# Gated and hard attention layers merged into one program, with last-step outputs, normalisation and Q/K/V projections run chunk by chunk

## What was changed

The three layer programs become one, so nothing waits for the gated program's end. The weights of Q, K and V are loaded and split at the gated layer's start. In the last step the hidden and output parts of a finished chunk are put between the gate products of chunks 2 and 3, and the output tiles are normalised four at a time (a Newton inverse root on VectorE takes the place of ScalarE's root). After the gates of chunk 3 the projections run by chunk of 512 nodes; V in pieces between. Q and K parts of one chunk are stored to DRAM (1 MB) and come back by 16 DMAs that put the four copies in place; the 16 VectorE copies go. Scores of heads 0 to 3 wait for those heads' DMAs of all chunks, heads 4 to 7 for theirs. The order of the attention units is the same.

```diff
-def mean_and_gated_layers(c, S):
+def mean_gated_and_hard_layers(c, S):
 # tensor, gated layer
         with pe.Fori(0, STEPS - 1) as s:
-            step(s, True)
-        step(STEPS - 1, False)
-        hidden(2, 0)
-        hidden(2, 1)
-        output(0)
-        output(1)
-        output(2)
+            step(s)
...
+        gates(last, 2, {0: lambda: hidden(0, 0), 1: lambda: hidden(0, 1), 2: lambda: output(0),
+                        3: lambda: hidden(1, 0), 4: lambda: hidden(1, 1), 5: lambda: output(1)})
+        def turns_after(j, g):
+            pe.wait_ge(t_made, FT * (j + 1))
+            stream.turns(pe, g)
+
+        gates(last, 3, {1: lambda: hidden(2, 0), 2: lambda: hidden(2, 1), 3: lambda: turns_after(2, 0),
+                        4: lambda: output(2), 5: lambda: stream.turns(pe, 1)})
+        pe.wait_ge(gate_read, GT * NC * STEPS + 3)
+        hard.query_key(pe, 0)
         hidden(3, 0)
         hidden(3, 1)
+        turns_after(3, 2)
+        pe.wait_ge(y_made, 12)
+        hard.value(pe, range(0, 8))
+        pe.wait_ge(hard.v_low, 8)
         output(3)
+        pe.wait_ge(y_made, NT)
+        hard.value(pe, range(8, 12))
+        hard.query_key(pe, 1)
+        stream.turns(pe, 3)
+        hard.query_key(pe, 2)
+        hard.query_key(pe, 3)
+        hard.value(pe, range(12, 16))
 # vector, gated layer
+        update_state(last, 3)
+        stream.lows(dve, 2)
+        hard.query_key_low(dve, 0)
         hidden_low(3)
+        stream.keeps(dve, 2, 1)
+        hard.value_low(dve, range(0, 8))
         output(3)
+        stream.stats(dve, 3, x_made)
+        stream.lows(dve, 3)
+        hard.value_low(dve, range(8, 12))
+        hard.query_key_low(dve, 1)
...
 # hard attention
+    def query_key(pe, j):
...
+        for half in range(2):
+            for m in range(2):
+                n = 4 * j + 2 * half + m
+                if n >= 3:
+                    pe.wait_ge(k_low if (n - 3) % 2 else q_low, (n - 3) // 2 + 1)
                 f = 0
                 for k in range(FT):
                     for a, b in PARTS3:
...
+    def sync(sp):
+        for j in range(NC):
+            sp.wait_ge(q_low, 2 * (j + 1))
+            sp.wait_ge(k_low, 2 * (j + 1))
+            cols = slice(j * CH, (j + 1) * CH)
+            sp.dma_start(flat_dram[:, :, :, :, cols].rearrange("a m b p n -> p (a m b) n"),
+                         flat[j % 2].rearrange("p a m b n -> p (a m b) n")).then_inc(flat_stored[j], 16)
+            sp.wait_ge(flat_stored[j], 16)
+            for half in range(2):
+                for m, (dst, parts) in enumerate(zip((qs, ks), STACK)):
+                    for g in range(4):
+                        sp.dma_start(dst[HD * g:HD * (g + 1), 4 * half:4 * half + 4, cols],
+                                     flat_dram[half, m, parts[g], :, cols].rearrange("(h p) n -> p h n", p=HD)
+                                     ).then_inc(stacked[half], 16)
...
+        def first(k):
+            if k < 2:
+                pe.wait_ge(stacked[k], 16 * 8 * NC)
...
-                nc.vector.tensor_copy((ks if m else qs)[HD * h:HD * (h + 1), 4 * half + h, :],
-                                      flat[HD * h:HD * (h + 1), m, half, STACK[m][h], :]).then_inc(copied, 1)
```

More of the change, by code:

```diff
@@ L1432, in step @@
                     next_sums(s, j + 1)
[L1433 to L1448, removed]
+                gates(s, j, {g: (lambda h=h: turn(s, *h)) for g, h in TURNS[j].items()})
+            passes(x_low, CB * NC * (s + 1))
+            passes(sp_kept, 2 * (NC * s + 3) + 1)
+            sums_of(0, list(range(0, 10)))
+            turn(s, 3, 0)
+            sums_of(0, [10, 11])
+            turn(s, 3, 1)
+            sums_of(0, [12, 13])
+            passes(sp_kept, 2 * NC * (s + 1) + 1)
+            sums_of(0, [14, 15])
         def hidden(j, g):
@@ L1455, in hidden @@
                 pe.wait_ge(t_made, FT * (j - 1) + g + 1)
+            elif g:
+                pe.wait_ge(x_low, CB * NC * STEPS)
+            if g and j == 3:
+                pe.wait_ge(stream.kept_dve, 4)
             n = 0
@@ L1510, in low_parts, with update_reset @@
                                                ).then_inc(x_low, 1)
-        def update(s, j, between=None):
+        def update_reset(s, j):
             at = FT * (NC * s + j)
@@ L1549, in step @@
                     low_parts(s, j + 1)
-                update(s, j, hidden_early if not more and j == NC - 1 else None)
-            if more:
-                low_parts(s + 1, 0)
+                update_reset(s, j)
+                update_state(s, j)
+            low_parts(s + 1, 0)
         def hidden_low(j):
@@ L1576, in vector @@
         low_parts(0, 0)
+        hard.prepare_vector(dve)
         with dve.Fori(0, STEPS - 1) as s:
-            step(s, True)
-        step(STEPS - 1, False)
-        output(0)
+            step(s)
+        for j in range(NC - 1):
+            low_parts(last, j + 1)
+            update_reset(last, j)
+            if j < 2:
+                update_state(last, j)
+        stream.begin(dve)
+        hidden_low(0)
+        output(0)
+        stream.stats(dve, 0, x_made)
+        hidden_low(1)
+        output(1)
+        update_state(last, 2)
+        stream.lows(dve, 0)
+        update_reset(last, 3)
+        stream.stats(dve, 1, x_made)
+        stream.lows(dve, 1)
         hidden_low(2)
-        output(1)
+        stream.keeps(dve, 0, 1)
         output(2)
+        stream.keeps(dve, 1, 1)
+        stream.stats(dve, 2, x_made)
+        update_state(last, 3)
+        stream.lows(dve, 2)
+        hard.query_key_low(dve, 0)
         hidden_low(3)
+        stream.keeps(dve, 2, 1)
+        hard.value_low(dve, range(0, 8))
         output(3)
+        stream.stats(dve, 3, x_made)
+        stream.lows(dve, 3)
+        hard.value_low(dve, range(8, 12))
+        hard.query_key_low(dve, 1)
+        stream.keeps(dve, 3, 1)
+        hard.query_key_low(dve, 2)
+        hard.query_key_low(dve, 3)
+        hard.value_low(dve, range(12, 16))
     def scalar(act):
@@ L1635, in step @@
                     high_parts(s, j + 1)
[L1636 to L1645, removed]
+                update(s, j, after={g: (lambda h=h: keep(s, *h)) for g, h in TURNS[j].items()})
@@ L1710, in hard_attention_layer @@
-def hard_attention_layer(c, S):
+            step(s)
+        high_parts(last, 1)
+        update(last, 0)
+        high_parts(last, 2)
+        update(last, 1)
+        high_parts(last, 3)
+        update(last, 2, lambda: hidden_both(1), {0: lambda: hidden(0, 0), 1: lambda: hidden_last(0)},
+               lambda: stream.highs(act, 0))
+        update(last, 3, lambda: highs_and_keeps(1), {1: lambda: hidden(2, 0), 2: lambda: hidden_last(2),
+                                                     3: lambda: stream.keeps(act, 0, 0)},
+               lambda: stream.highs(act, 2))
@@ L1717, in hard_attention_layer @@
+        hard.query_key_high(act, 0)
+        hidden_both(3)
+        stream.keeps(act, 2, 0)
+        hard.value_high(act, range(0, 8))
+        stream.highs(act, 3)
+        hard.value_high(act, range(8, 12))
+        hard.query_key_high(act, 1)
+        stream.keeps(act, 3, 0)
+        hard.query_key_high(act, 2)
+        hard.query_key_high(act, 3)
+        hard.value_high(act, range(12, 16))
+    return sync, tensor, vector, scalar
+def hard_attention_layer(c, S, after):
     nc, dram = c.nc, c.dram
@@ new lines, in prepare_vector @@
+    def prepare_vector(dve):
+        link = Chain(dve, chain)
+        dve.wait_ge(w_loaded, 16 * 8)
+        split.vector(dve)
+        link(nc.vector.tensor_scalar(k_bias, w32[:, 3 * FT * D:3 * FT * D + 1], split.scale, STATE_SCALE * DOWN,
+                                     ALU.mult, ALU.mult))
+        link(nc.vector.tensor_scalar(back, split.plain, 1.0 / (H * STATE_SCALE * DOWN), None, ALU.mult))
+        link(nc.vector.tensor_scalar(sq, split.scale, STATE_SCALE * DOWN, None, ALU.mult))
+        link(nc.vector.tensor_scalar(bias, be, sq, sq, ALU.mult, ALU.mult))
+        dve.sem_inc(consts, 1)
@@ L1827, in _ @@
-            pe.wait_ge(k_full, 2 * NC)
-            pe.wait_ge(stacked, 16 * 48)
-            pe.wait_ge(copied, 16)
-            pe.wait_ge(v_low, NT)
-            pe.wait_ge(v_high, NT)
-            def score(i, k, half):
-                n = 16 * i + k
-                if not (isinstance(i, int) and n == 0):
-                    pe.wait_ge(maxed, 2 * (n - 1) + half + 1)
-                for q in range(2):
-                    col = HALF * half + CH * q
-                    mm = nc.tensor.matmul(c.psum[:, 2 * half + q, :],
-                                          qs[:, k % H, bass.ds((2 * i + k // H) * P, P)],
-                                          ks[:, k % H, col:col + CH], start=True, stop=True)
-                mm.then_inc(scored, 1)
@@ L1844, in take @@
-            def take(i, k):
-                n = 16 * i + k
-                h, u = k % H, (k // H) % 2
-                pe.wait_ge(turned_kept, n + 1)
```

(307 more changed lines are left out.)

363 lines of the change are left out of this document (101 added, 262 removed).

## The program it belongs to

```python
h = jnp.maximum(_layernorm(x), 0.0)
# gated layer: 5 steps, then two dense layers
for _ in range(5):
    a = jnp.concatenate([Af @ (state @ in_W.T + in_b), Af.T @ (state @ out_W.T + out_b), state], axis=-1)
    r = sigmoid(a @ r_W.T + r_b); z = sigmoid(a @ z_W.T + z_b)
    h_hat = tanh(concatenate([a[:, :512], r * state], -1) @ h_W.T + h_b)
    state = (1.0 - z) * state + z * h_hat
x = x + tanh(state @ o1_W.T + o1_b) @ o2_W.T + o2_b
h = jnp.maximum(_layernorm(x), 0.0)
# hard attention: 8 heads of 32
Q, K, V = (split_heads(h @ W.T) for W in (WQ, WK, WV))
attn = einsum('hqd,hkd->hqk', Q, K) * SCALING + (Q @ we.T + be)
attn = softmax(where(adj > 0, attn, -inf), -1)
hard = (attn == max(attn, -1)) / 8
x = x + merge_heads(einsum('hqk,hkd->hqd', hard, V))
```

## Where the time went without the edit

| | |
|---|---|
| median of the runs | 2080.38 us (2079.23 to 2080.53) |
| profiled execution, its span | 2079.8 us, 2078.0 us |
| PE, DVE, ACT, POOL busy over the span | 87%, 50%, 42%, 17% |
| busy from 1600 to 1720 us: PE, DVE, ACT | 77.9, 89.9, 51.1 of 120 us |
| granted TensorE clock, 1600 to 1640, 1640 to 1680, 1680 to 1720 us | 0.86, 0.67, 0.84 |

### Profiler output for the unedited kernel

The page is one execution under the profiler, slowest core; times in us unless marked ns, Lnnn a source line. Parts: engine busy times, 40 slices in busy tenths (PEclk is TensorE's granted clock), DMA queues, the critical chain, the costliest instruction groups (busy, mean ns, idle before and its releaser), DMA issues. The chain is left out here.

```text
span 2078.0 us, 35269 instructions
## 1 busy us (share of the span) xinstructions
PE 1812.7 (87%) x14464; PEld 996.9 (48%) x14464; DVE 1028.8 (50%) x1783; ACT 869.0 (42%) x897; POOL 349.2 (17%) x81
## 2 busy tenths in 40 slices
PE   5369999699999999999999999999999477777776
PEld 4249898355444444444444444444444234444444
DVE  5779987846122212221222112221223879999997
ACT  5639984411111311132112211221113348888887
POOL 2000000000000000000000000000000008999996
PEclk9579999799999999999999999999999689999999
DMA  8411110001000000000000000000000050000000
GB/s 308 168 76 43 44 43 3 24 0 71 1 1 1 1 1 1 1 1 1 1 1 1 1 1 1 1 1 1 1 1 0 16 122 4 9 5 5 8 5 8
DMA packets 17264, 50.74 MB, mean 24 GB/s; under 512 B 3688, under 2 KB 11496, under 8 KB 13800
## 3 DMA queue, kind: packets, MB, share of 16 engines
q1 hardware_dynamic: 17136, 48.85, 7.0%
HBM read 36.91 MB, written 5.64 MB: 20 GB/s over the span
## 5 line engine op out<-in xcount | busy, mean ns | idle before, releaser
L988 PE MATMUL psum<-arena 128*128 128x512 fp8e4 x2816 | 614.8, 380 | 8.1 <-DVE arena L1508 7.5
L1394 PE MATMUL psum<-arena 128*128 128x512 f16 x2160 | 487.0, 380 | 0.0
L988 PEld LDWEIGHTS psum<-arena 128*128 128x128 f16 x2816 | 274.9, 98 | 339.3 <-issue 11.7
L1949 DVE CUSTOM_DVE_ANT_0 arena<-psum,arena 128x1024 f32<-128x1024 f32 x256 | 313.4, 1252 | 29.1 <-issue 23.1
L1394 PEld LDWEIGHTS psum<-arena 128*128 128x128 f16 x2160 | 201.5, 98 | 253.7 <-issue 27.1
L1996 POOL TENSOR_SCALAR arena<-arena 128x2048 uint8<-128x2048 f32 x48 | 260.8, 5440 | 90.5 <-DVE arena L1949 90.4
L1508 DVE SCALAR_TENSOR_TENSOR arena<-psum,arena 128x512 f16<-128x512 f32 x80 | 55.3, 692 | 436.2 <-ACT arena L1595 436.2
L481 POOL PARTITION_ALL_REDUCE scales<-scales x5 | 1.8, 359 | 1556.9 <-DVE scales L463 1556.9
L1604 ACT ACTIVATE arena<-psum,arena,scales 128x512 f32<-128x512 f32 x120 | 93.3, 777 | 368.6 <-PE psum L1394 368.6
L1839 PE MATMUL psum<-arena 128*128 128x512 f16 x512 | 154.8, 390 | 94.1 <-DVE arena L1949 89.3
L689 PE MATMUL psum<-arena 128*128 128x132 f16 x2048 | 190.3, 221 | 13.4 <-DVE arena L802 7.3
(11 more groups left out here) (205 smaller groups left out, 1682.2 us busy)
## 6 DMA issues: line engine op xcount, KB each, us to landing
arena<-in_adj_dram SPq DMA_DIRECT2D x16, 1024.0 KB, 6.8
arena<-s_rows_dram SPq DMA_DIRECT2D x8, 1024.0 KB, 4.9
arena<-arena SPq DMA_DIRECT2D x48, 128.0 KB, 2.3
parts_dram<-arena SPq DMA_DIRECT2D x1, 3392.0 KB, 9.5
arena<-parts_dram SPq DMA_DIRECT2D x1, 3392.0 KB, 10.8
arena<-in_L_WgT_dram SPq DMA_DIRECT2D x1, 2304.0 KB, 14.8
arena<-in_x_dram SPq DMA_DIRECT2D x1, 2048.0 KB, 10.5
out_dram<-arena SPq DMA_DIRECT2D x16, 128.0 KB, 1.7
```

The source lines that it names most:

```text
L988: mm = nc.tensor.matmul(c.psum[:, bank, :], values[:, j, k * P:(k + 1) * P], moving[b // FT][:, j, chunk * CH:(chunk + 1) * CH], start=(j ...
L1394: mm = nc.tensor.matmul(bank, mp[b][:, k, g * P:(g + 1) * P], mov, start=False, stop=(last and n == total))
L1949: nc.vector.tensor_tensor_reduce(scores[:, k % 4, at], c.psum[:, 2 * half:2 * half + 2, :].rearrange("p b n -> p (b n)"), mask[:, (k // H) ...
```

## Forecast, written ahead of the run

Bound: the 101 us from last gate product to first score product, no engine full. Gates end 1622, plus 44 us chain, plus about 36 us DMA: scores near 1702, then 373 us of attention; 2077 us predicted, range 2058 to 2097.

## Measured

Run time went up by 0.51%.

The changed kernel takes 2090.3 us (median of five runs, 2089.6 to 2091.87) against 2080.38 us before: a ratio of 1.0051, 95% interval 1.0037 to 1.0066. It is 9.9 us slower, where 3 us faster was forecast. The profiled execution spans 2088.0 us, against 2078.0 us before.

A forecast was written before the change was run, and what follows sets the result against it.

The forecast's parts named there:

- the time moves with the start of the scores: Attention units after the first score product keep their 373 us, so kernel time follows when scores start, forecast near 1702 us.
- the DMA rounds of chunks 1 to 3 set it: After Q/K of chunk 1 is ready near 1666 us, three rounds of store, wait and loads set the scores' start.
- Moves its end to about 1622 us: Output, hidden and transpose work (10.6, 2.8, 4.3 us) put ahead delays the last gate product's end from 1603.9 us.
- I estimate the chain at 44 us: Ordered work from the last gate product to Q/K of chunk 1, hand-overs included, making chunk 1 ready near 1666 us.
- 12.3 us a chunk: Q/K through DRAM: 1 MB store about 4.9 us, a wait, sixteen loads 7.4 us; three chunks about 36 us.
- The other side that I named: Stacking in 1 KB pieces no faster than old moves, 17 us a chunk, scores near 1717; slower by over 0.2%: 0.35.
- The likeliest case: Scores start near 1702 us, some 3 us earlier, for 2077 us; faster by over 0.2% had chance 0.43.

## Review

### Why the prediction was wrong

The kernel became 9.9 us slower (2090.3 us against 2080.38 us), while 2077 us was forecast. The main cause is the path of Q and K through DRAM: 1 MB stored, a wait, then 2 MB loaded, per chunk, on one queue, with three of the four rounds starting only after chunk 1 is ready at 1677 us. The projections were done at 1693.4 us, 10.5 us earlier than the 1703.9 us of before, but the scores started at 1718.28 us, after 25.76 us in which TensorE waited for the DMA. With all the loads carrying chunk 0's data and without the stores of chunks 2 and 3, so that the loads were over before the projections were, the kernel took 2072.2 us, 18.1 us less. With the Q/K products of chunks 1 and 2 merely put ahead of the value products, and the same work and DMAs, it took 2077.6 us, 12.7 us less. With the stores issued by ScalarE, so that none stood behind loads, it took 2084.7 us, only 5.6 us less: the greater part of the wait is that so much is left to move after chunk 1 is ready, the lesser part the order of stores and loads.

Point by point:

- That the time moves with the start of the scores, and that the DMA rounds of chunks 1 to 3 set it, held: the score start moved by +13.4 us, the time by +9.9 us. Of the difference 3.4 us of the span came back in the attention units, which I had taken as unchanged (373 us; 369.7 measured).
- "Moves its end to about 1622 us" for the last gate product: it was 1626.6. I had added the busy times of the work put in front (17.7 us) and no waits. One wait of 4.53 us was there: TensorE needed a copy by VectorE of transposed tiles, and in VectorE's order it stood behind low parts that waited for ScalarE. Behind that wait the granted clock was 0.64, and twelve gate products took 4.26 us instead of 2.76. With the copy put first the last gate product ended at 1620.1 us, earlier than forecast, and the kernel took 2086.1 us, 4.2 us less.
- "I estimate the chain at 44 us" from the last gate product to Q/K of chunk 1: it took 50.6, the largest miss. TensorE was busy for 30.9 of them, so waits and hand-overs took 19.7 us, where 44 us leave 13. The trace shows 5.78 us of TensorE waiting in Q/K of chunk 0, where the low parts stood behind normalisation and state update on VectorE, and 6.76 us in the values, where they stood behind the normalisation of the last tiles.
- "12.3 us a chunk", 36 us in all, for the store and loads of chunks 1 to 3: it was 14 us a chunk and 41.1 us. I had counted sixteen loads at their issue time, 7.4 us. They do issue in 7.42 us, but move at 234 GB/s, which for 2 MB is 9 us; so a backlog stood in the queue, and the stores of chunks 2 and 3 landed 6.8 and 6.4 us after their issue, not 4.9. The store of chunk 1 took 5.9 us with no load ahead of it: its data moved at some 345 GB/s for about 3.2 us, then 12 to 25 GB/s went on for 1.5 us. What held that tail back is not shown.

So the chain of steps was the right one and three of its terms were too small, by 4.6, 6.6 and 5.1 us, together 16.3 us on the score start. The first and the third were taken from busy and issue times, without the waits between engines and the backlog in the queue; the second had an allowance for hand-overs, but one taken from no row, and too small. The other side that I named, in which loads in 1 KB pieces need 17 us a chunk and the kernel 2092 us, came near the time partly by luck: a chunk took 14 us, the DMA made 5 of the 16 us, and waits on VectorE most of the rest. The likeliest case should have lain nearer to it, as a chain with little slack adds up every hand-over that was overlooked.

### What to carry to other kernels

When work is overlapped by chunks, ask when the first chunk of the last serial resource is ready, not when the last one is: here Q/K of chunk 1 stood behind values and outputs that were needed only later, and moving it and Q/K of chunk 2 ahead was worth 12.7 us of a 2090 us kernel without any less work. A store and a load back that replace moves inside SBUF must be priced at the rate at which the loads land, with the backlog that they leave to the next store, and not at their issue rate. Where several in-order engines hand tiles to each other, add the waits behind unrelated work in each engine's order, since a sum of busy times leaves them out.

### What the runs showed of the hardware that was not expected

The loads of 128 KB, in pieces of 1 KB to 32 partitions, settled at some 234 GB/s, while the store of 1 MB from all 128 partitions ran at up to 392 GB/s in the same queue. The DMA view of the kernel after, from 1704.9 to 1719 us in 40 equal slices (first row the busy share in tenths, second GB/s), shows the tail of chunk 2's loads, the store of chunk 3, a gap until its wait was over, and chunk 3's loads:

```profile
DMA  9999999999999995100005777978999999979899
GB/s 233 235 235 235 224 233 235 250 334 366 381 392 386 383 328 198 49 6 0 0 6 134 195 192 195 317 253 221 256 288 227 206 264 250 218 186 183 192 276 267
```

The DMA engines are as busy at 234 GB/s as at 390, so a busy share near 1 didn't mean that they moved all they can. The Trainium skill ("DMA: Bandwidth & Descriptors", Bandwidth) gives 341 GB/s for a 1 MB load to 128 partitions issued from GpSimd; these loads, smaller and to 32 partitions, stayed a third below it, and the measurement decides here. Pieces of 1 KB alone don't hold them back, as the store goes in such pieces too (all 3386 packets of this window are under 2 KB). The moves inside SBUF of the kernel before, also of 128 KB to 32 partitions but in pieces of 4 KB, ran at some 205 GB/s, no faster. That points to the 32 partitions rather than to the pieces, but no run here changed their number, the size of one DMA or the direction alone.
